# BatchNorm's second moments about the first item's mean, and 14 items no longer turned back

### What does this kernel compute?

```python
# x: (16, 1024, 64, 64) f32
xr = group_norm(x, 32).reshape(b, c, 16, 4, 16, 4).mean(axis=(3, 5))   # 16 x 16 positions
q, k, v = split(einsum('bchw,oc->bohw', xr, w_qkv), 3)                 # 8 heads of 32
out = softmax(l2norm(q) @ l2norm(k).T * temperature) @ v               # (b, 256, 16, 16)
out = jax.image.resize(out, (b, 256, 64, 64), 'bilinear')
out = einsum('bchw,oc->bohw', out, w_proj)                             # 1024 channels
mean, var = out.mean((0, 2, 3)), out.var((0, 2, 3))                    # over the whole batch
out = (out - mean) * rsqrt(var + 1e-5) * gamma + beta
return x + out
```

### Which lines change?

- An item is centred about the mean of item 0 over all 256 positions (kept in centre_row), not about the mean of its own first 64 positions. TensorE computes that mean once, as a row and as a column. VectorE centres right behind normalise, ahead of the new item's chunk_dev.
- The Gram product is taken of a_c, not a_t, and so waits for the centring. The Gram matrix of the tables keeps its column means. Its copy g_sb moves to a buffer of its own, with two more columns per block (a constant and zero), so that the covariance product also gives the sum over positions; a product has 258 and 130 columns where it had 256 and 128.
- The position sums of each item (mu, batch_means) and the mean matmul per item are gone. Only the two own items are turned back to att; that of the other 14 goes, with ScalarE's copies of it, and the q and k transposes no longer wait for them.
- A channel's variance is its second moment less the square of its mean's offset; a BatchNorm product has 258 columns where it had 273.
- The fifth early reload waits for the last item's last mixing product, not for its covariance.
- The table of ones comes with the constants, not from a memset.

```diff
     group = (p[:, None] // GROUP == p[None, :] // GROUP) / GROUP
 
     gram = np.kron(u.T @ u, u.T @ u) / (B * PIX)
-    gram = gram - gram.mean(0, keepdims=True)
     gram = gram.reshape(LC, P, POS).transpose(1, 0, 2).reshape(P, LC * POS)
     rows = np.zeros((P, H))
     for r in range(H):
...
 
-        EXTRA = 1 + B
-        cov = sb("cov", [P, 3, P + EXTRA])
-        cov_flat = cov[:, :, :].rearrange("p k n -> p (k n)")
-        cov_rows = (cov_flat[:, 0:TD + EXTRA], cov_flat[:, TD + EXTRA:TD + 2 * EXTRA + P])
+
+        EXTRA = 2
+        HALF = P + EXTRA
+        cov = sb("cov", [P, 2 * P + HALF + EXTRA])
+        cov_rows = (cov[:, HALF:HALF + TD + EXTRA], cov[:, 0:HALF])
+        mixed_block = slice(2 * HALF, 2 * HALF + P)
+
+        g_sb = sb("g_sb", [P, LC, CC * HALF])
+        g_blocks = g_sb[:, :, :].rearrange("p l (k n) -> p l k n", n=HALF)
         o_sb = sb("o_sb", [P, CC, POS])
 
...
             sp.wait_ge(squared, B * TILES)
             sp.wait_ge(scored, B * ROUNDS)
             reload(LATE[3])
-            sp.wait_ge(cov_done, B)
+            sp.wait_ge(mixed, B * ROUNDS)
             reload(LATE[4])
 
...
                 if c >= 0:
                     copy_gram(c)
-                    copy_attention(c)
                 square(b, 5)
                 if a >= 0:
...
@@ -713,39 +708,31 @@
 
             def centre(c):
 
-                dve.wait_ge(at_mean, c + 1)
-                dve.tensor_tensor(a_c[:, :, :], a_t[:, :, :], bank(mean_bank(c))[:, 0:TD].unsqueeze(1)
+                if c == 0:
+                    dve.wait_ge(at_mean, 1)
+                    dve.tensor_copy(centre_row, bank(mean_bank(c))[:, 0:TD])
+                    dve.tensor_copy(cov[:, 1:1 + 2 * HALF:2 * HALF - EXTRA], bank(mean_bank(c))[:, TD:TD + CC])
+                wait(dve, cov_done, c)
+                dve.drain()
+                dve.tensor_tensor(a_c[:, :, :], a_t[:, :, :], centre_row.unsqueeze(1)
                                   .to_broadcast([P, LC, TD]), ALU.subtract).then_inc(centred, 1)
 
             def add_cov(c):
                 dve.wait_ge(cov_done, c + 1)
-                blocks = bank(cov_bank(c))[:, 0:3 * P].rearrange("p (k n) -> p k n", k=3)
+                blocks = bank(cov_bank(c))[:, 0:2 * HALF + P]
                 if c < B - 1:
-                    dve.tensor_tensor(cov[:, :, 0:P], cov[:, :, 0:P], blocks, ALU.add)\
+                    dve.tensor_tensor(cov[:, :], cov[:, :], blocks, ALU.add).then_inc(cov_added, 1)
+                else:
+                    dve.scalar_tensor_tensor(cov[:, mixed_block], blocks[:, mixed_block], 2.0, cov[:, mixed_block],
+                                             ALU.mult, ALU.add)
+                    dve.tensor_tensor(cov[:, 0:2 * HALF], cov[:, 0:2 * HALF], blocks[:, 0:2 * HALF], ALU.add)\
                         .then_inc(cov_added, 1)
-                else:
-                    dve.scalar_tensor_tensor(cov[:, 1, 0:P], blocks[:, 1, :], 2.0, cov[:, 1, 0:P],
-                                             ALU.mult, ALU.add)
-                    dve.tensor_tensor(cov[:, 0:3:2, 0:P], cov[:, 0:3:2, 0:P], blocks[:, 0:3:2, :],
-                                      ALU.add).then_inc(cov_added, 1)
 
             def double_mixed():
 
-                dve.tensor_scalar(cov[:, 1, 0:P], cov[:, 1, 0:P], 2.0, None, ALU.mult)
-
-            def batch_means():
-
-                dve.wait_ge(att_copied, B)
-                dve.tensor_reduce(mu_mean[:, :], mu[:, :, :], AX.X, ALU.add)
-                dve.drain()
-                dve.tensor_scalar(cov[:, 0:CC, P], mu_mean[:, :], 1.0 / (B * POS), None, ALU.mult)
-                dve.tensor_scalar(mu_mean[:, :], mu_mean[:, :], 1.0 / B, None, ALU.mult)
-                dve.drain()
-                for cc in range(CC):
-                    dve.tensor_scalar(cov[:, cc, P + 1:], mu[:, cc, :], mu_mean[:, cc:cc + 1],
-                                      1.0 / (POS * float(np.sqrt(B))), ALU.subtract, ALU.mult)
-
-            dve.wait_ge(set_up, 2)
+                dve.tensor_scalar(cov[:, mixed_block], cov[:, mixed_block], 2.0, None, ALU.mult)
+
+            dve.wait_ge(set_up, 3)
             dve.wait_ge(con_landed, 16)
             for b in range(B - 1):
                 a, c = b - 1, b - 2
...
                 chunk_dev(b, 0)
                 if c >= 0:
                     normalise(c)
+                    centre(c)
                 chunk_var(b, 0)
                 if a >= 0:
                     copy_v(a)
                     norms_qk(a)
-                if c >= 0:
-                    centre(c)
-                if a >= 0:
                     scale_qk(a)
                 pool_tile(b, 4)
...
             chunk_sums(b, 0)
             norms_qk(a)
             normalise(c)
+            centre(c)
             chunk_dev(b, 0)
             copy_v(a)
             chunk_var(b, 0)
             scale_qk(a)
-            centre(c)
             pool_tile(b, 4)
             pool_tile(b, 5)
...
             def bn_variance(k, n):
 
                 dve.wait_ge(bn_product, k + 1)
-                dve.tensor_copy(bn_cols[:, k, :], bank(n)[:, P:P + EXTRA])
+                products = bank(n)[:, 0:TD + EXTRA]
+                dve.tensor_copy(bn_cols[:, k, :], products[:, P:HALF])
                 dve.tensor_tensor_reduce(
                     out=bn_junk[:, 0, :].rearrange("p (k n) -> p k n", k=CC),
-                    in0=bank(n)[:, 0:2 * (P + EXTRA)].rearrange("p (k n) -> p k n", k=2)[:, :, 0:P],
+                    in0=bank(n)[:, 0:2 * HALF].rearrange("p (k n) -> p k n", k=CC)[:, :, 0:P],
                     in1=wp_n[:, TILE_OF[k], :].rearrange("p (k n) -> p k n", k=CC),
                     scale=1.0, scalar=0.0, op0=ALU.mult, op1=ALU.add,
-                    accum_out=bn_within[:, k:k + 1]).then_inc(bn_read, 1)
+                    accum_out=bn_second[:, k:k + 1]).then_inc(bn_read, 1)
                 dve.drain()
-                dve.tensor_tensor_reduce(
-                    out=bn_junk[:, 1, 0:B], in0=bn_cols[:, k, 1:], in1=bn_cols[:, k, 1:],
-                    scale=1.0, scalar=0.0, op0=ALU.mult, op1=ALU.add,
-                    accum_out=bn_between[:, k:k + 1])
+                dve.tensor_tensor(bn_offset[:, k:k + 1], bn_cols[:, k, 0:1], bn_cols[:, k, 0:1], ALU.mult)
+                dve.tensor_tensor(bn_mean[:, k:k + 1], bn_cols[:, k, 0:1], bn_cols[:, k, 1:2], ALU.add)
                 dve.drain()
-                dve.tensor_tensor(bn_var[:, k:k + 1], bn_within[:, k:k + 1], bn_between[:, k:k + 1], ALU.add)
+                dve.tensor_tensor(bn_var[:, k:k + 1], bn_second[:, k:k + 1], bn_offset[:, k:k + 1], ALU.subtract)
                 dve.drain()
                 dve.tensor_scalar(bn_var[:, k:k + 1], bn_var[:, k:k + 1], 0.0, EPS_BN, ALU.max, ALU.add)\
                     .then_inc(bn_var_ready, 1)
...
 
             def turn_qk(a):
 
-                wait(pe, att_copied, min(a, B - 2))
...
                                             o_sb[:, cc, lc * P:(lc + 1) * P], ident)
                 last.then_inc(o_turned, 1)
 
-            def position_mean(c):
-                pe.wait_ge(normed, c + 1)
-                pe.matmul(bank(mean_bank(c))[:, 0:TD], lhsT=ones[0:NEAR, :], rhs=a_t[0:NEAR, 0, :],
-                          start=True, stop=True, skip_group_check=True).then_inc(at_mean, 1)
+            def first_mean():
+
+                pe.wait_ge(normed, 1)
+                for lc in range(LC):
+                    pe.matmul(bank(mean_bank(0))[:, 0:TD], lhsT=ones, rhs=a_t[:, lc, :], start=(lc == 0),
+                              stop=(lc == LC - 1), skip_group_check=True)
+                for cc in range(CC):
+                    col = TD + CC - 1 - cc
+                    for lc in range(LC):
+                        last = pe.matmul(bank(mean_bank(0))[:, col:col + 1], lhsT=a_t[:, lc, cc * P:(cc + 1) * P],
+                                         rhs=ones[:, 0:1], start=(lc == 0), stop=(lc == LC - 1),
+                                         skip_group_check=True)
+                last.then_inc(at_mean, 1)
 
             def gram_product(c):
-                if gram_bank(c) == mean_bank(c):
-                    pe.wait_ge(centred, c + 1)
+                pe.wait_ge(centred, c + 1)
+                if gram_bank(c) == 2:
+                    pe.wait_ge(v_copied, B)
                 for lo in range(LC):
                     for lc in range(LC):
                         last = pe.matmul(bank(gram_bank(c))[:, lo * TD:(lo + 1) * TD],
-                                         lhsT=gram[:, lc, lo * P:(lo + 1) * P], rhs=a_t[:, lc, :],
+                                         lhsT=gram[:, lc, lo * P:(lo + 1) * P], rhs=a_c[:, lc, :],
                                          start=(lc == 0), stop=(lc == LC - 1), skip_group_check=True)
                 last.then_inc(gram_done, 1)
 
             def turn_back(c):
-                wait(pe, att_copied, c)
-                if back_bank(c) == cov_bank(c):
```

(67 more changed lines are left out.)

### Where does the old version spend its time?

The page is one execution under the profiler, slowest core; times in us unless marked ns, Lnnn a source line. Parts: engine busy times, 40 slices in busy tenths (PEclk is TensorE's granted clock), DMA queues, the critical chain, the costliest instruction groups (busy, mean ns, idle before and its releaser), DMA issues.

```text
span 1028.7 us, 11760 instructions; the slowest of 8 cores (1019.1 to 1028.7 us)
## 1 busy us (share of the span) xinstructions
PE 853.0 (83%) x3874; PEld 516.6 (50%) x3874; DVE 746.9 (73%) x842; ACT 787.2 (77%) x1058; POOL 651.7 (63%) x650
## 2 busy tenths in 40 slices
PE   0055889998999899989998989898998899999970
PEld 0033546555555556555555555555554556655530
DVE  2254777896879788878887888787886766577770
ACT  3366787998899799979897989797987744577760
POOL 4477777777777769786877777777776610444320
PEclk9996697998899799988998999897996999999995
DMA  9999999999999999999999999999999536499998
GB/s 278 336 343 338 336 339 340 341 344 340 343 342 342 341 343 342 342 341 339 344 345 344 342 343 343 340 342 340 340 341 340 169 113 205 175 298 324 354 346 312
DMA packets 25597, 329.44 MB, mean 320 GB/s; under 512 B 2624, under 2 KB 3648, under 8 KB 6080
## 3 DMA queue, kind: packets, MB, share of 16 engines
q1 hardware_dynamic: 25536, 328.69, 93.8%
HBM read 295.12 MB, written 33.55 MB: 320 GB/s over the span
## 4 chain that ended last, share of the span: by engine, by line
DMA 32%; PE 28%; DVE 13%; POOL 9%; issue 7%; ACT 2%; SPq 2%; POOLq 1%; DVEq 1%; ACTq 0%
DMA slots<-item 32%; POOL slots L370 8%; PE ps L1274 8%; DVE slots L633 8%; PE ps L934 6%; PE ps L987 2%; PE ps L1038 2%; PE ps L1236 2%; SPq L291 2%; PE ps L1014 2%; PE ps L1002 2%; DVE slots L695 1%; DVE neg_max L687 1%; PE ps L950 1%; ACT slots L485 1%
## 5 line engine op out<-in xcount | busy, mean ns | idle before, releaser
L485 ACT ACTIVATE slots<-slots 128x4096 uint8<-128x4096 f32 x128 | 476.7, 3737 | 57.7 <-DMA slots<-item 57.7
L370 POOL TENSOR_TENSOR slots<-slots 128x2048 f32<-128x2048 f32 x95 | 430.1, 4535 | 85.5 <-DMA slots<-item 75.4
L633 DVE TENSOR_REDUCE slots<-slots 128x256 f32<-128x2048 f32 (+1 forms) x128 | 361.6, 2828 | 43.2 <-POOL slots L370 43.0
L934 PE MATMUL ps<-slots 128*128 128x512 f32 x512 | 269.6, 663 | 2.9 <-POOL slots L412 2.9
L950 PE MATMUL ps<-slots 128*128 128x256 f32 x512 | 146.3, 423 | 5.9 <-POOL slots L412 5.9
L934 PEld LDWEIGHTS ps<-slots 128*128 128x128 f32 x512 | 100.0, 210 | 96.1 <-issue 95.4
L513 ACT ACTIVATE slots<-ps,neg_max 128x256 f32<-128x256 f32 x256 | 118.9, 492 | 31.5 <-DVE neg_max L687 17.2
L950 PEld LDWEIGHTS ps<-slots 128*128 128x128 f32 x512 | 102.5, 210 | 51.7 <-issue 34.1
L687 DVE TENSOR_REDUCE neg_max<-ps 128x4 f32<-128x1024 f32 x64 | 78.1, 1220 | 45.4 <-PE ps L987 45.3
L903 DVE TENSOR_TENSOR slots<-slots,ps 128x1024 f32<-128x1024 f32 x64 | 78.0, 1220 | 22.4 <-ACT ps L609 19.9
L987 PE MATMUL ps<-slots 32*128 32x256 f32 x512 | 78.8, 428 | 14.5 <-ACT slots L504 11.3
(11 more groups left out here) (100 smaller groups left out, 932.2 us busy)
## 6 DMA issues: line engine op xcount, KB each, us to landing
slots<-item SPq DMA_DIRECT2D x138, 2048.0 KB, 25.2
out<-slots SPq DMA_DIRECT2D x14, 2048.0 KB, 29.2
out<-slots SPq DMA_DIRECT2D x8, 512.0 KB, 16.3
slots<-w_qkv_t SPq DMA_DIRECT2D x1, 3072.0 KB, 33.9
wp_t<-w_proj_t SPq DMA_DIRECT2D x1, 1024.0 KB, 19.2
wp_n<-w_proj SPq DMA_DIRECT2D x1, 1024.0 KB, 21.6
con<-tables SPq DMA_DIRECT2D x1, 460.0 KB, 4.3
```

The lines of the kernel that those rows point to most:

```text
L370: pool.tensor_tensor(paired_rows[m % 2].rearrange("p (a r w) -> p a r w", r=2, w=W), rows[:, :, 0:2, :], rows[:, :, 2:4, :], ALU.add)\
L485: act.activation(junk[:, n % 2, :], slots[:, s, :], ACT.Square, bias=slots[:, s, 0:1], scale=-1.0, accum_out=sumsq[:, b % 2, t:t + 1]).the ...
L633: dve.tensor_reduce(dst, src, AX.XY, ALU.add).then_inc(pooled_done, 1)
L934: last = pe.matmul(bank(lc), lhsT=pooled[:, t, lc * P:(lc + 1) * P], rhs=w_t[:, t, 0:2 * TD], start=(t == 0), stop=(t == TILES - 1), skip_ ...
```

### How long did it take before?

| | before |
|---|---|
| median of 3 runs | 1035.13 us (1029.62 to 1035.65) |
| profiled execution: its own time / its span | 1030.47 us / 1028.7 us |
| TensorE matmul busy | 853.0 us (83%), 3874 instructions |
| TensorE weight load busy | 516.6 us (50%) |
| VectorE busy | 746.9 us (73%), 842 instructions |
| ScalarE busy | 787.2 us (77%), 1058 instructions |
| GpSimd busy | 651.7 us (63%), 650 instructions |
| HBM read / written | 295.12 MB / 33.55 MB, 320 GB/s over the span |

### What did the forecast say?

The prediction took the DMA stream to bound the first 800 us and the stores to feed the output. A chain saving of 0.9 us plus 1 us for the earlier reload gave about -2 us, to 1033 us, range 1025 to 1039 us.

### What happened to the run time?

Run time went down by 0.54%.

| | before | after |
|---|---|---|
| median of 6 runs each | 1035.39 us (1029.62 to 1044.58) | 1027.01 us (1026.02 to 1031.02) |
| ratio after / before, 95% interval | | 0.9946 [0.9924, 0.9967] |
| profiled execution: its own time / its span | 1030.47 / 1028.7 us | 1027.29 / 1025.5 us |
| HBM read / written | 295.12 / 33.55 MB | 295.19 / 33.55 MB |

The kernel after is 0.54% faster, 5.6 us of 1035 (0.9946 x 1035.39 = 1029.8), with an interval of 3.4 to 7.9 us. The medians in the table lie 8.4 us apart; what follows goes by the ratio, the more cautious of the two. In part of the executions of most kernels some cores run longer at a lower granted clock (in one of the kernel before, 1037 us at 0.905 beside 1021 us at 0.932), and the ratios leave out only those executions that stood out. Over the 8 cores the mean span of the profiled executions fell from 1025.0 to 1021.0 us.

What follows compares the result with a forecast made beforehand.

Steps and rivals of the forecast that it cites:

- The stream is bound by the DMA, so the work taken out beside it gives nothing: First 800 us, DMA share 1.00: dropping 14 items' position mean, transposes back and ScalarE copies was expected to give nothing.
- The change can count only between the last tile's landing and the first store: Effects were expected only from the last tile's landing near 805 us to the first store at 890.09 us.
- The chain behind the stream, -0.9 us: Work after the last landing: +0.3, -0.7, -0.3 and -0.2 us were summed to -0.9 us.
- +0.3 us for the centring ahead of the group statistics: Last item's head: centring on VectorE goes first, GpSimd's normalisation starts about 0.8 us later; net +0.3 us.
- -0.7 and -0.3 us for two mean matmuls: TensorE: item 14's position mean saves its whole 0.70 us, item 15's about 0.3, as the gram product awaits centring.
- -0.2 us for BatchNorm's first column: BatchNorm's first column loses 15 of 273 columns and a reduction over items, estimated at 0.2 us saved.
- The earlier fifth reload, -1 us: Issued near 874 instead of 883 us, it no longer shares with the first stores, whose end releases reloads; 1 us saved.
- The slower side,: Last items: centring ahead of group statistics delays pairing and the chain by 0.8 us per chunk, outweighing the rest; 1037 us.

### Why the time came inside the range, and for another reason than predicted

**The main cause.** The change made the kernel 5.6 us faster (ratio 0.9946 [0.9924, 0.9967]) where 2 us were forecast, and most of that is no saving of work: the forecast range of 1025 to 1039 us held the result by luck. The change moved a block of ones into the table of constants, which grew in DRAM from 920 to 1048 columns, by 64 KB. With nothing but that width changed, and every compute instruction as before, the kernel before ran at 0.9967 [0.9938, 0.9997] of its time, a mean span of its cores of 1017.5 us against 1020.9 us. At a width of 1176 columns it ran at 0.9921 [0.9868, 0.9973], on a chip where the executions of one kernel lay up to 17.5 us apart; among those under 1030 us the medians were 1024.4 and 1027.8 us, again 3.4 us apart. With the width put back to 920 the kernel after ran at 0.9999 [0.9973, 1.0026] of the kernel before. The 3.4 us of the table and 0.9 us of shorter chain, read in profiles, make 4.3 us, inside the measured 3.4 to 7.9 us. How the table's size in DRAM reaches the time is not shown; that it moves where the tensors lie there is an inference.

**The stream is bound by the DMA, so the work taken out beside it gives nothing: right as far as the runs tell.** The kernel before without turning the 14 items back took 0.9987 [0.9968, 1.0007] of its time, which leaves room for up to 3.3 us; the kernel after with all of them turned back kept its gain (0.9934 [0.9908, 0.9959]), so the gain doesn't come from there.

**The change can count only between the last tile's landing and the first store: this is the step that failed.** The prediction put the landing near 805 us (810.3 us in the slowest core) and the effect on what lies ahead of it at nothing since the DMA share is 1.00 there. But streams with a share of 1.00 ran at different rates. In the first pair of profiles 265 MB arrived in 774.9 us after and 777.5 us before, and 3.3 of the 4.0 us by which the mean span of the cores fell lay ahead of the first reload. In a second set of runs it was 772.5 and 772.1 us in two kernels made from after, against 775.6 us in both made from before. In these pairs the table and the instructions differ together. Where the table was varied by itself, the profiles don't show it: the kernel before with the wide table and the kernel after with the narrow one lay only 1.1 us apart (772.1 and 773.2 us), while their timed runs lay 3.6 us apart in the mean span of the cores (1017.5 and 1021.1 us). So that the wider table saves time is measured, and that it does so through a faster stream is likely, not shown. The diff showed the larger table; the prediction gave it no term.

**The chain behind the stream, -0.9 us: right in sign, -0.6 us in the profiles.** It was to be +0.3 us for the centring ahead of the group statistics, -0.7 and -0.3 us for two mean matmuls, -0.2 us for BatchNorm's first column. At one width of the table, 1176 columns, the profiles give -0.6 us from the first reload to the first store (65.6 to 65.0 us); in the first pair it was -0.3 us (66.5 to 66.2 us). Another -0.3 us comes from there to the last tile's stores, most likely from the seven later BatchNorm columns, which were left out of the sum and were not tested alone. No timed pair can tell 0.9 us from zero.

**The earlier fifth reload, -1 us: not found.** The next reload, which waits for the end of the first tile's stores, did come sooner, 8.6 us behind the first store instead of 9.7. But with the early reload put alone into the kernel before the ratio was 1.0005 [0.9984, 1.0025], and the kernel after with the late one still had 0.9950 [0.9932, 0.9968]. The time from the last tile's first store to the end stayed at 32.0 us (32.1 before).

**The slower side,** the centring ahead of the statistics delaying the pairing and the chain behind it by 0.8 us a chunk, came true in its first half only. Counted from VectorE's reduction of the last item's second tile, GpSimd's pairing started at 23.35 us instead of 22.61 us, but VectorE's sums behind it at 28.21 instead of 28.07 us: on VectorE the centring had only moved from behind the work on v, q and k to ahead of it, and both places are ahead of the next tile's reduction, which began at 21.17 instead of 21.03 us.

On the rate of the stream, the Trainium skill's page "HBM Reference", section "Specifications (TRN2)", gives about 358 GB/s per core when both cores of a pair stream. The traces agree in kind: 341 to 344 GB/s from 100 to 780 us at a DMA share of 1.00, below that figure on every core. That fits a stream bound by the memory rather than by the DMA engines, but no run here tells the two apart. The page "DMA: Bandwidth & Descriptors" of the Trainium skill, section "Latency and other measured facts", tells of copies between HBM tensors whose rate falls with the distance between the partitions' rows (207 GB/s per direction at 512 KiB, 103 at 4 MiB), and infers, unverified, that streams in lock step meet on the same channels. The items' rows here are 16 KB long and follow each other, and the effect is 0.3%, so no run here shows that rule.

### What carries over to other kernels?

Where a kernel is bound by eight cores' loads from DRAM, a change in the size of any tensor there is a change of its own: run the old instructions with the new sizes before a gain of half a per cent is put down to the instructions. To see whether work beside a saturated stream matters, take it out of the old kernel and put it back into the new one; if neither moves the time, the cause is in neither. And split the span at events that every version has (first reload, first store, last store), averaged over all cores, since one number of the slowest core mixes the parts.

### What did the runs show of the hardware that was not expected?

- A stream with a DMA share of 1.00 ran at rates that differ by 0.3 to 0.4% within a set: 777.5 or 774.9 us for 265 MB in one set of runs, 775.6 or 772.3 us in another, with three or more loads in flight throughout. The 16 KB packets took 768 and 765 ns in core 0 of the first pair.
- 64 KB of zeros that no instruction reads, added to one table in DRAM, took 0.33% [0.03, 0.62] off the time. With 128 KB it was 0.79% [0.27, 1.32] by the ratio and 0.33% among the executions under 1030 us.
- The same kernel before had medians of 1035.39, 1041.22, 1028.63 and 1039.06 us in four sets of runs, the last three on different chips, a spread of 1.2%, over twice the effect that was looked for.
